# A staged transformer on one core: transposition of score maxima, lag of the second scores, and where zero rows are sent

### Which function is being tuned?

```python
x = x + conv_attention(gn(x))              # one head, softmax over 1024 tokens, 4 batches
x = x + scaled_attention(gn(x))            # 8 heads of 16, at 1024, 256 and 64 tokens
t = tokens(x)
t = t + causal_attention(ln(t))
t = t + silu_experts(ln(t))                # 16 experts, top 2, tokens scattered to routed rows
t = t + edge_attention(ln(t))              # 8 heads of 16, 1024 tokens, a bias for each key
t = t + gelu_experts(ln(t))                # 8 experts, top 2

# each attention of several heads, for each batch and head:
s   = einsum('bhdn,bhdm->bhnm', q, k) * scale (+ bias)
att = softmax(s, axis=-1)
o   = einsum('bhnm,bhdm->bhdn', att, v)
```

### What does the change do?

It has four parts. In the attentions of several heads the transposition of a chunk's maxima moves from the middle of its slot to the end, behind the value product. For 1024 tokens the lag of the second scores goes from 10 slots to 11, and the reciprocal of the sums goes from LAG + 4 to LAG + 6, so from 14 to 17 slots behind. In the first attention the input copies on GpSimd no longer wait for the zero rows: the first buffer of zero rows is made behind the first copy, and the row numbers of the second are written behind the gather.

```diff
--- before.py
+++ after.py
@@ -319,15 +319,16 @@
             if search:
                 search.prepare(pool)
             pool.tensor_copy(xs[:], m.xnT[:, 0, :]).then_inc(S["staged"], 1)
+            if routed:
+                aim_spare(pool, zeros, zeroed, cleared, 0)
             for b in range(1, B):
-                if routed:
-                    pool.wait_ge(S["staged"], b)
-                    aim_spare(pool, zeros, zeroed, cleared, b - 1)
-                    pool.wait_ge(zeroed, b + 1)
                 pool.wait_ge(S["v_made"], b)
                 pool.tensor_copy(xs[:], m.xnT[:, b, :]).then_inc(S["staged"], 1)
             if search:
                 search.gather(pool)
+            if routed:
+                for k in range(1, ROUTED_TILES // STEP_TILES):
+                    aim_spare(pool, zeros, zeroed, cleared, k)
 
         @block.tensor
         def _(pe):
@@ -642,7 +643,7 @@
     G = R if whole else 1
     HP = min(4, 512 // CH) if whole else 1
     GR = 4 // HP
-    LAG = T + (6 if whole else 2)
+    LAG = T + (6 if whole else 3)
     NUSES = CPB * (UC // G + 1)
     LOADS = 2 * len(Q_PART) * 16
     assert NUSES % 2 == 0 and SLOTS % 2 == 0
@@ -865,14 +866,14 @@
                         second_pass(of, place, range(GR // 2))
                     for u in units[R // 2::G] if G == 1 else ():
                         first_pass(range(u, u + G))
-                    turned, at_ = behind(b, k, 1)
-                    if at_ % T == T - 1 and turned is not None:
-                        turn_maxima(turned, at_ // T)
                     if of is not None:
                         second_pass(of, place, range(GR // 2, GR))
                     of, place = behind(b, k, LAG + 1)
                     if of is not None:
                         mix(of, place)
+                    turned, at_ = behind(b, k, 1)
+                    if at_ % T == T - 1 and turned is not None:
+                        turn_maxima(turned, at_ // T)
 
             over_batches(pe, emit)
 
@@ -1006,7 +1007,7 @@
                         if not whole and over(b) and place // T >= NH:
                             divide_chunk(of, place // T)
                     if not whole:
-                        of, place = behind(b, k, LAG + 4)
+                        of, place = behind(b, k, LAG + 6)
                         last_half = over(b) and place == SLOTS - 1
                         if of is not None and place % (NH * T) == NH * T - 1 and not last_half:
                             invert(of, place // (NH * T))
```

### Where does the old version spend its time?

One profiled execution on the slowest core, in us unless ns is written; L12 is line 12 of the kernel. 1 busy time (PEld: TensorE's weight loads), 2 busy tenths in 40 slices (PEclk: granted clock), 3 DMA queues, 4 the chain that ended last, 5 costly groups with the idle time before them and its releaser, 6 DMA issues. The chain is left out here.

```text
span 2194.1 us, 29801 instructions
## 1 busy us (share of the span) xinstructions
PE 1707.9 (78%) x9116; PEld 854.5 (39%) x9116; DVE 1395.4 (64%) x2755; ACT 994.4 (45%) x1816; POOL 258.0 (12%) x273
## 2 busy tenths in 40 slices
PE   4959597698999996486877289633899999976698
PEld 3737344122222222243555178612222222216476
DVE  4733488686878776626676334365877778855566
ACT  2525233165666672202444166423366666662243
POOL 1010100200001000000022545401000000000000
PEclk9979798699999997596988589856799999996799
DMA  2270024528323200003000132117232222200000
GB/s 84 99 116 1 17 96 156 77 35 122 73 54 60 51 11 2 28 2 121 1 21 20 39 102 64 64 49 233 37 50 50 50 49 49 49 14 1 20 0 38
DMA packets 114816, 120.85 MB, mean 55 GB/s; under 512 B 22979, under 2 KB 88971, under 8 KB 113691
## 3 DMA queue, kind: packets, MB, share of 16 engines
q1 hardware_dynamic: 101118, 102.07, 21.3%
q0 software_dynamic: 13600, 17.58, 2.6%
HBM read 77.38 MB, written 41.75 MB: 54 GB/s over the span
## 5 line engine op out<-in xcount | busy, mean ns | idle before, releaser
L924 ACT ACTIVATE heads_prob<-heads_t_bank 128x512 f32<-128x512 f32 (+1 forms) x1064 | 554.4, 599 | 433.6 <-PE heads_t_bank L842 433.2
L943 DVE TENSOR_REDUCE heads_mx<-heads_n_bank 128x1 f32<-128x1024 f32 (+2 forms) x536 | 624.9, 1206 | 165.7 <-PE heads_n_bank L823 162.8
L823 PE MATMUL heads_n_bank<-heads_ks,heads_qs 96*128 96x512 bf16 (+1 forms) x1024 | 331.5, 408 | 84.3 <-DMA heads_ks<-bias_parts 29.7
L842 PE MATMUL heads_t_bank<-heads_qs,heads_ks 99*128 99x512 bf16 (+1 forms) x1024 | 315.9, 389 | 17.3 <-DMA heads_qs<-heads_mrows 11.2
L856 PE MATMUL heads_o_bank<-heads_prob,heads_vs 128*32 128x512 f32 x2048 | 277.4, 614 | 0.2
L823 PEld LDWEIGHTS heads_n_bank<-heads_ks,heads_qs 96*128 96x128 bf16 (+1 forms) x1024 | 79.0, 99 | 380.7 <-issue 140.7
L842 PEld LDWEIGHTS heads_t_bank<-heads_qs,heads_ks 99*128 99x128 bf16 (+1 forms) x1024 | 96.9, 99 | 200.4 <-ACT heads_prob L924 95.9
L2203 DVE TENSOR_TENSOR experts_hidT<-experts_gate,experts_hp_bank 128x256 f32<-128x256 f32 x80 | 33.7, 422 | 109.1 <-ACT experts_gate L2180 101.8
L2305 DVE SCALAR_TENSOR_TENSOR x_channels<-experts_o_bank,combine,x_channels 128x128 f32 (+1 forms) x256 | 72.1, 345 | 41.9 <-PE experts_o_bank L2261 40.8
L2147 PE MATMUL experts_hp_bank<-experts_xT,experts_w_now 128*128 128x128 f32 x640 | 92.1, 289 | 6.0 <-ACT experts_w_now L2185 3.0
L1132 PE MATMUL in_c_bank<-padded,scale_diag 128*128 128x512 f32 (+1 forms) x198 | 84.8, 588 | 5.1 <-ACT scale_diag L1164 5.1
(11 more groups left out here) (329 smaller groups left out, 2308.9 us busy)
## 6 DMA issues: line engine op xcount, KB each, us to landing
edges_text<-edges_targets SPq DMA_DIRECT2D x16, 512.0 KB, 3.8
heads_wide<-heads_inverse_d POOLq DMA_DIRECT2D x14, 512.0 KB, 8.2
heads_qs<-scale_q_parts SPq DMA_DIRECT2D x48, 128.0 KB, 4.8
heads_ks<-scale_k_parts SPq DMA_DIRECT2D x48, 128.0 KB, 7.2
heads_qs<-edge_q_parts SPq DMA_DIRECT2D x48, 128.0 KB, 4.7
heads_ks<-edge_k_parts SPq DMA_DIRECT2D x48, 128.0 KB, 7.0
routed_x<-attn_zeros SPq DMA_DIRECT2D x2, 2600.0 KB, 17.6
experts_xs<-routed_x SPq DMA_DIRECT2D x16, 325.0 KB, 3.2
```

What stands on the lines that cost most here:

```text
L823: last = pe.matmul(ps[0:TN, at_:at_ + CH], query(b, slice(0, KB), s, h, j, t * TN, TN), key(b, slice(0, KB), s, j, i * CH, CH), start=True ...
L842: last = pe.matmul(t_ps[i][0:TN, first:first + CH], key(of, slice(0, KM), c // NH, j, t * TN, TN), query(of, slice(0, KM), c // NH, c % NH ...
L924: act.activation(to[:], t_ps[score_bank(of, place, g)[0]][0:TN, 0:HP * CH], ACT.Exp, scale=scale).then_inc(exped, 1)
L943: dve.tensor_reduce(mx[:, u % UC:u % UC + G], scores, AX.X, ALU.max, negate=True).then_inc(first_used, 1)
```

### How long did it take before?

| | before |
|---|---|
| time, median of three runs | 2190.73 us (2189.78 to 2193.12) |
| the profiled execution, time and span | 2195.91 us, 2194.1 us |
| TensorE (PE) busy | 1707.9 us, 78% |
| VectorE (DVE) busy | 1395.4 us, 64% |
| ScalarE (ACT) busy | 994.4 us, 45% |
| exponentials of the heads L924 | x1064, mean 599 ns |
| maxima of the heads L943 | x536, mean 1206 ns |
| first passes L823, one matmul of a pair | x1024, mean 408 ns |
| mean granted TensorE clock | 0.872 of full |

### What was expected?

TensorE was taken to set the pace in the two attentions of several heads, where most of the change acts. The terms -24 - 15 + 4 - 2 - 25 = -62 us gave 2129 us, with 2115 to 2147 as the range.

### Did it help?

Run time went down by 3.0%.

The kernel after takes 2124.36 us as the median of nine runs (2118.14 to 2133.52), where the kernel before took 2191.01 us in ten runs beside it (2179.83 to 2194.53). The ratio is 0.9701, with a 95% interval of 0.968 to 0.9721: 66.7 us less. The profiled execution took 2123.61 us, its span is 2121.8 us, and the mean granted clock is 0.880 instead of 0.872.

A forecast was written before the change was run, and what follows sets the result against it.

The forecast's parts named there:

- Input copies: First attention: copies no longer wait for the zero rows' transfer, so TensorE gets back 23.88 us; minus 24 us, 1 more from clock.
- low clock: First attention, behind TensorE's stall: 1 us more gained from the low clock there.
- The second transfer behind the gather: First attention: the second zero rows' transfer starts after the gather and ends long before that stage does.
- Transposition: Attentions of several heads: a transposing slot falls from 4.15 to about 3.4 us; with 32 chunks, minus 24 us.
- Reciprocal: Attentions of several heads: two slots more should end VectorE's 34.5 us of waits and TensorE's next bank wait; minus 15 us.
- late rows of maxima, better covered: Attentions of several heads: with one slot more of lag, late rows give back perhaps 2 us.
- Lag: Attentions of several heads: filling and emptying slots, about 2.4 us each, less one full slot; plus 2 us a stage, 4 in all.
- The way to the other side: Next half's queries and keys fetched a slot later: TensorE waits 10 us in each of 12 halves, 2240 us; slower 0.02.

### Why was the prediction right, and where its terms were off?

The kernel went from 2191.0 to 2124.4 us, ratio 0.9701 (0.968 to 0.9721). Forecast were 2129 us, 62 us less, with 2115 to 2147 as the range; on a second chip the same two kernels were 56.7 us apart. The main cause of the outcome is that three waits of the critical path ended: TensorE's wait for an input copy in the first attention, its wait for a bank in each slot with a transposition, and VectorE's wait for the sums. With one part at a time undone, the input copies cost 22.0 us of the first attention, the transposition 11.2 us and the reciprocal 18.6 us of the edge attention. The mechanisms were named rightly. That the sum came so close is in part luck: the reciprocal's gain was put far too low, and a collision of transfers that the prediction did not have took most of the difference back.

- **Input copies, 25 us forecast.** TensorE had waited 23.88 us for a copy that stood behind the zero rows' transfer. The first attention became 26.9 us shorter in the traces, and with only this part put back it was 22.0 us longer, with a wait of 19.9 us. The mechanism is right. Its low clock was put at 1 us; from one run of the projection behind the stall to the next (L343, 138.02 to 145.50) it took 7.48 us at a granted clock of 0.50 rising to 1.00, and 4.48 us in the kernel after, so 3.0 us. The wait varies with the transfer: from the first issue of zero rows to GpSimd's going on it took 17.7 us in one trace and 14.3 us in the other. The second transfer behind the gather cost nothing, as forecast.
- **Transposition, 24 us forecast.** The slot was put at 3.4 us and came to 3.39 to 3.57 us in most cases (3.9 in some), from 4.14 to 4.28. What is left is the wait of the next first pass for the second maximum, 0.29 to 0.8 us. With the transposition back in mid slot, the 15 slots of a stage cost 9.6 us (edge) and 9.9 us (scaled) more, and the edge attention as a whole 11.2 us. So the term is some 20 us, a little under the forecast: the first of the 15 took 4.36 us either way. The kernel as a whole lost 16.7 us by it.
- **Reciprocal, 15 us forecast.** This term was mis-sized, and it has two sides. VectorE's waits of 34.5 us went to nothing. Putting the reciprocal back cost the edge attention 18.6 us in seven cases, 2.7 us each: a wait of VectorE also delays the next maxima, and two slots lengthened (one to 4.6 us in place of 2.84, and the transposing one behind it to 4.8 in place of 3.5). Taken twice, for both stages, that would be 37 us. But in the scaled attention the same move cost nothing when undone, 429.7 us either way, so it gains about 19 us net.
- **What gave the other half back.** The later reciprocal also sends its spreading later, 512 KB over 128 partitions, into the early loads of the coarser scales. SyncE then needed 15.23 us to issue six loads instead of 2.83, the small rows of maxima waited behind them, and TensorE stood 22.0 us (20.1 us in a second trace) where it stood 3.0 us with the reciprocal alone put back, and 8.8 us in the kernel before. With the spreading cut to 16 KB for 4 partitions (a kernel that leaves out the division by the sums in 14 of 16 half batches), the wait was gone, the stage took 406.1 us instead of 429.7 and the kernel 2102.6 instead of 2119.3 us. This is why the scaled attention gained 7.1 to 11.9 us and the edge attention, which loads nothing early, 28.6; without the large spreading the scaled one would have gained 35.5 us (441.6 to 406.1). The prediction had no such term. It said that late rows of maxima, better covered, would give back 2 us; in the scaled attention the one long wait for them grew by 11 to 13 us over the kernel before.
- **Lag, plus 4 us less 2 us forecast.** With the second scores back at 10 slots, and the reciprocal left where it is, the edge attention was 1.8 us longer, not shorter. The longer lag costs little: filling takes 2.2 us more (26.5 to 28.7 from the first first pass to the first second scores) and emptying 1.5 us more (27.0 to 28.4), while one full slot of 2.83 us goes, so 0.9 us; the prediction took 2 us a stage. What it gives back is the larger part, about 2.7 us: with 10 slots TensorE and its weight loads waited 1.7 and 3.0 us in that stage for late rows of maxima, and with 11 slots not at all. So here the rows were better covered, as forecast. In the scaled attention the lag made no difference beyond chance (430.1 against 429.7 us).
- **The way to the other side**, that the fetch of the next half's queries and keys a slot later would stop TensorE at each half, did not come. In the traces after, TensorE waits for heads_ks only before the first pass of each stage, 25.0 and 29.9 us, as before (26.1 and 29.7). Its price was not what its terms add up to either: 2190.7 - 37 + 12 x 10 is 2274 us, not 2240.

With one part undone at a time, the kernel took 19.8 us (input copies), 16.7 us (transposition), 23.1 us (reciprocal) and 4.3 us (lag) more than the kernel after, 64 us together, where the whole change was worth 56.7 us on the chip of that kernel and 66.7 us in the first measurement. The parts need not add up, since in the scaled attention the long wait for rows of maxima was shorter in each of the four runs (14.4, 13.4, 3.0 and 17.9 us) than in the two traces of the kernel after (22.0 and 20.1). What stays open: why that wait varied from 13.4 to 22.0 us over five traces with the reciprocal 17 slots behind, and why the untouched causal attention took from 283.5 to 290.7 us.

### What carries over to other kernels?

A step that waits for another engine's bank belongs behind work that needs nothing from that engine; the gain is read from one slot and counted by the chunks. A consumer that is put off to end a wait puts off everything it sends: look at which transfers of others it will now meet, and which small, urgent transfer stands in a queue behind those. Where two stages share the code, compare their gains, since the difference shows the collision that the sum hides.

### What did the runs show of the hardware?

One spreading of 512 KB on GpSimd's queue and 26 loads on SyncE's queue slowed each other. Without early loads beside it the spreading held its consumer for 7.3 us; among them it held it for 22.4 us. The transfers moved 124 GB/s from 470 to 480 us after the start with the 16 DMA engines busy (share 1.16 in the profile), and 208 GB/s in the same stretch with the reciprocal put back two slots, when the spreading had just ended (share 1.14). The Trainium skill, "DMA: Bandwidth & Descriptors", "Issuing engines are not separate DMA queues", says that transfers of the scalar, sync and gpsimd engines run on the same 16 DMA engines and interleave. The traces agree: the two queues slowed each other as these numbers show. What they add is that the issuing engine itself is then held, though not at once: the first twelve loads, around the start of the spreading, were issued at the usual pace (3.03 and 2.81 us for six), the next six took 15.23 us, against 2.83 us without it. A small transfer behind is so even issued late: the rows of maxima went out at 495.54 us, though their transposition stood at 486.33 in the same trace; in the kernel before they followed it by 1.4 us (517.74 to 519.15). It also lands late: TensorE went on 16.3 us after the last issue of the rows, long after the spreading had ended (490.53), and 10.8 us after it in the kernel before, where only early loads ran ahead of them.
